# Gated linear attention: decay groups bounded by zeros, full-precision products, two buffers and a new order of the work

## The diff under test

The decays are now cut at group borders by zeros that lie in two `dec` buffers (set once by GpSimd; ScalarE writes only between them), so the window tables and GpSimd's products with them go. Five groups of 16 rows remain, at rows 0, 16, 32, 64 and 96, with zero weights in the gaps. Keys x queries and masked scores x values become single fp32 matmuls; projections and gates stay in three parts. The block of late queries and early keys uses 48 rows, and the block of early queries and late keys isn't computed. `qs`, `ks` and `dec` have two buffers. TensorE, ScalarE and VectorE get a new order. `am` is now 128 x 384.

```diff
-KG = 16; NG = 7; GR = NG * KG
+GROUPS = (0, 16, 32, 64, 96)
+CROSS = 48
+NEAR = (64, 96)
+GR = 112
+AM = 3 * P
...
-def decay_windows():            # six tables of 112 x 256
+def decay_starts():             # two tables of 112 x 256
+    w = np.zeros((GR, 2, S), np.float32)
+    for g, ref in ((0, 64), (1, 192), (2, 128)):
+        r = slice(KG * g, KG * g + KG)
+        w[r, 0, ref] = 1.0
+        w[r, 1, ref - 1] = 1.0
+    for h in range(2):
+        w[NEAR[h]:NEAR[h] + KG, 0, 64 * h::P] = GROW
...
 # GpSimd
-            def g_low_x(n, u):   # val_lo = gx - val_hi
...
-            def g_windows(n):    # qwn, kwn, dq, dk: four products with win
...
+            pool.memset(dec, 0.0).then_inc(s_gc, 1)
+            pool.memset(fk, 0.0).then_inc(s_gc, 1)
 # TensorE
             def g_products(n):
-                for t in range(TB):
-                    keys = slice(P * t, P * t + P)
-                    i = mm3(pe, pair_a[:, 0, S * t:S * t + S], qk_hi[:, 1, keys], qk_lo[:, 1, keys],
-                            qk_hi[:, 0, :], qk_lo[:, 0, :], True, True)
+                for at, rows, k, q in ((0, GR, 0, 0), (P, CROSS, 0, 1), (2 * P, GR, 1, 1)):
+                    k, q = slice(P * k, P * k + P), slice(P * q, P * q + P)
+                    i = pe.matmul(pair_a[:, 0, at:at + P], qk[0:rows, 1, k], qk[0:rows, 0, q], start=True, stop=True)
...
             def g_output(n, u):
-                            i = mm3(pe, out_bank(u, q)[:, cols], am_hi[:, t, tok], am_lo[:, t, tok],
-                                    val_hi[:, u, t, cols], val_lo[:, u, t, cols], False, part == 1 and t == q)
+                            tok = slice(P * (q + t), P * (q + t) + P)
+                            i = pe.matmul(out_bank(u, q)[:, cols], am[:, tok], val[:, u, t, cols], start=False,
+                                          stop=part == 1 and t == q)
...
                 def period(n, u, ...):
-                    if nxt:
-                        g_project(n + 1, 1 - u)
-                        g_values(n + 1, 1 - u)
                     if prev:
                         g_output(n - 1, 1 - u)
                     if cur:
                         g_gate_in(n, u)
                     if nxt2:
                         g_turn(n + 2, u)
+                    if nxt:
+                        g_project(n + 1, 1 - u)
                     if cur:
                         g_products(n)
+                    if nxt:
+                        g_values(n + 1, 1 - u)
 # ScalarE
             def g_activate(n, u):
...
-                act.activation(dec, dt, ACT.Copy, bias=0.5, scale=-0.5).then_inc(g_.de, 1)
+                for rows, cut in (((0, 32), P), ((32, CROSS), 0), ((NEAR[0], GR), 64)):
+                    to, of = dec[rows[0]:rows[1], u], dt[rows[0]:rows[1]]
+                    if cut:
+                        to, of = (v.rearrange("p (w s) -> p w s", s=cut)[:, :, 1:] for v in (to, of))
+                    i = act.activation(to, of, ACT.Copy, bias=0.5, scale=-0.5)
+                i.then_inc(g_.de, 1)
-            def g_high_qk(n):    # qk_hi
-            def g_high_am(n):    # am_hi
...
                 def period(n, u, ...):
-                    if prev:
-                        g_high_am(n - 1)
                     if prev2:
                         g_normalise(n - 2, u)
                     if nxt2:
                         g_norm(n + 2, u)
-                    if nxt:
-                        g_activate(n + 1)
-                    if cur:
-                        g_high_qk(n)
                     if prev:
                         g_squares(n - 1, 1 - u)
-                    if nxt:
-                        g_high_x(n + 1, 1 - u)
-                        g_high_values(n + 1, 1 - u)
                     if nxt2:
                         g_high_turned(n + 2, u)
                     if prev:
                         g_gate(n - 1, 1 - u)
+                    if nxt:
+                        g_high_x(n + 1, 1 - u)
+                        g_activate(n + 1, 1 - u)
+                        g_high_values(n + 1, 1 - u)
 # VectorE
             def g_scans(n, u):
+                dve.tensor_tensor_scan(fq, dec[:, u], win[:, 0], 0.0, ALU.mult, ALU.add).then_inc(g_.sf, 1)
+                dve.tensor_tensor_scan(fk[0:CROSS, S - 2::-1], win[0:CROSS, 1, S - 2::-1], dec[0:CROSS, u, S - 1:0:-1],
+                                       0.0, ALU.add, ALU.mult).then_inc(g_.sb, 1)
             def g_decayed(n, u):
-                dve.reciprocal(fk[0:64], fq[0:64]).then_inc(g_.rc, 1)
+                for h in range(2):
+                    near = slice(NEAR[h], NEAR[h] + KG)
+                    f, t = (v[near].rearrange("p (t h s) -> p h t s", h=2, s=64)[:, h] for v in (fk, fq))
+                    i = dve.reciprocal(f, t)
...
-            def g_low_qk(n):     # qk_lo
-            def g_low_am(n):     # am_lo
-            def g_low_values(n, u):   # val_lo
...
                 def period(n, u, ...):
                     if prev:
                         g_masked(n - 1)
-                    if cur:
-                        g_scans(n)
-                    if prev:
-                        g_low_am(n - 1)
                     if nxt3:
                         g_stats(n + 3, 1 - u)
                     if cur:
-                        g_decayed(n)
-                        g_low_qk(n)
+                        g_scans(n, u)
+                        g_decayed(n, u)
+                    if nxt2:
+                        g_low_turned(n + 2, u)
                     if prev:
                         g_mean_square(n - 1)
-                    if nxt:
-                        g_low_values(n + 1, 1 - u)
-                    if nxt2:
-                        g_low_turned(n + 2, u)
```

More of the change, by code:

```diff
@@ L51 @@
 KG = 16
-NG = 7
-GR = NG * KG
+GROUPS = (0, 16, 32, 64, 96)
[3 more added lines that the diff above has]
+AM = 3 * P
 GROW = 2.0 ** 60
@@ L124, in spline_features @@
             np.ascontiguousarray(moments.astype(np.float32)))
-def decay_windows():
-    w = np.zeros((GR, 6, S), np.float32)
-    run, start, krun, kstart, qwin, kwin = (w[:, n] for n in range(6))
-    for g in range(4):
+def decay_starts():
+    w = np.zeros((GR, 2, S), np.float32)
+    for g, ref in ((0, 64), (1, 192), (2, 128)):
         r = slice(KG * g, KG * g + KG)
[L138 to L150, removed]
+        w[r, 0, ref] = 1.0
+        w[r, 1, ref - 1] = 1.0
+    for h in range(2):
+        w[NEAR[h]:NEAR[h] + KG, 0, 64 * h::P] = GROW
     return w
 def build(nc, x, a_wq, a_wk, a_wv, a_wo, b_wq, b_wk, b_wog, b_wig, g_weight, cpw_in, psi_in, feat_in, mom_in,
-          windows, out):
+          starts, out):
     outer = ExitStack()
@@ L246, in build @@
             in_lo = sb("in_lo", [P, LAG, 2 * S], F32R, ft)
-            causal01 = sb("causal01", [P, TB, S], F32, ft)
+            causal01 = sb("causal01", [P, AM], F32, ft)
             gw_row = sb("gw_row", [P, D], F32, ft)
-            win = sb("win", [GR, 6, S], F32, ft)
-            val_hi = sb("val_hi", [P, 2, TB, 2 * D], F32R, ft)
-            val_lo = sb("val_lo", [P, 2, TB, 2 * D], F32R, ft)
+            win = sb("win", [GR, 2, S], F32, ft)
+            val = sb("val", [P, 2, TB, 2 * D], F32, ft)
             gT_hi = sb("gT_hi", [P, 2, CT, S], F32R, ft)
             gT_lo = sb("gT_lo", [P, 2, CT, S], F32R, ft)
[L256 to L259, removed]
             junk = sb("junk", [P, D], F32, ft)
@@ L275, in build @@
         qk = gwork(2, GR)
-        qs, kt, ks, dt, dec, qwn, kwn, dq, dk, fq, fk = (gwork(1, GR)[:, 0] for _ in range(11))
+        am = am.rearrange("p t k -> p (t k)")[:, 0:AM]
+        qs, ks, dec = (gwork(2, GR) for _ in range(3))
+        kt, dt, fq, fk = (gwork(1, GR)[:, 0] for _ in range(4))
         wdx = nc.dram_tensor("wdx", [INTER + 1, D], F32, kind="Internal").ap()
@@ L371, in gla_semaphores @@
             f.bn, f.mv, f.nm, f.ve, f.xl = own("bn", 2), own("mv", 2), own("nm"), own("ve"), own("xl")
[L372 to L377, removed]
+            f.sf, f.rc, f.sb, f.qd, f.kd = own("sf"), own("rc"), own("sb"), own("qd"), own("kd")
+            f.am, f.vs = own("am"), own("vs")
+            f.dve = [f.bn, f.mv, f.nm, f.ve, f.xl, f.sf, f.rc, f.sb, f.qd, f.kd, f.am, f.vs]
+            f.rs, f.mr = own("rs"), own("mr")
             f.rr, f.mu, f.res = own("rr"), own("mu", 2), own("res")
-            f.pool = [f.rs, f.mr, f.gl, f.w, f.rr, f.mu, f.res]
+            f.pool = [f.rs, f.mr, f.rr, f.mu, f.res]
             f.xn, f.xh, f.gh, f.qs, f.kt, f.ks = own("xn", 2), own("xh"), own("gh"), own("qs"), own("kt"), own("ks")
-            f.dt, f.de, f.qkh, f.amh = own("dt"), own("de"), own("qkh"), own("amh")
+            f.dt, f.de = own("dt"), own("de")
             f.wh, f.sq, f.rm, f.gs = own("wh"), own("sq", 2), own("rm", 2), own("gs")
-            f.act = [f.xn, f.xh, f.gh, f.qs, f.kt, f.ks, f.dt, f.de, f.qkh, f.amh, f.wh, f.sq, f.rm, f.gs]
+            f.act = [f.xn, f.xh, f.gh, f.qs, f.kt, f.ks, f.dt, f.de, f.wh, f.sq, f.rm, f.gs]
```

(132 more changed lines are left out.)

## The program it belongs to

```python
def reference(x, ...):                      # x: 16 x 256 x 256, float32
    x = x + attn_a(layernorm(x), ...)       # causal softmax attention, 16 heads
    x = x + ffn(layernorm(x), ...)          # weights rebuilt from spline control points
    x = x + attn_b(layernorm(x), ...)       # gated linear attention: the change acts here
    return x + ffn(layernorm(x), ...)

def attn_b(x, Wq, Wk, Wog, Wig, g_weight):  # key width K = 16, value width 256
    k = sigmoid(x @ Wk.T)
    q = silu(x @ Wq.T) * K ** -0.5
    g = log_sigmoid(-k)
    # S = exp(g_t)[:, None] * S + k_t[:, None] * x_t[None, :];  o_t = q_t @ S
    o = scan(q, k, x, g)
    go = o @ Wog.T + x @ Wig.T
    return o * rsqrt(mean(o * o) + 1e-5) * g_weight * go * sigmoid(go)
```

## The kernel as it stood

| | before |
|---|---|
| median of 3 runs | 972.94 us (972.71 to 973.38) |
| the profiled execution | 969.64 us |
| its span in the trace | 967.9 us |
| mean granted TensorE clock | 0.951 |
| PE busy | 840.5 us (87%) |
| DVE busy | 690.2 us (71%) |
| ACT busy | 544.0 us (56%) |
| POOL busy | 402.8 us (42%) |

### Its profile

The page is one execution under the profiler, slowest core; times in us unless marked ns, Lnnn a source line. Parts: engine busy times, 40 slices in busy tenths (PEclk is TensorE's granted clock), DMA queues, the critical chain, the costliest instruction groups (busy, mean ns, idle before and its releaser), DMA issues.

```text
span 967.9 us, 21849 instructions
## 1 busy us (share of the span) xinstructions
PE 840.5 (87%) x7444; PEld 721.2 (75%) x7444; DVE 690.2 (71%) x1317; ACT 544.0 (56%) x1064; POOL 402.8 (42%) x465
## 2 busy tenths in 40 slices
PE   4599899999999977899999997877777569999997
PEld 4477677777777755788888887776676558888887
DVE  7567777777778763677776668888889536776765
ACT  3156455554555544666666655666665346666664
POOL 3922223222232242222223327899998543233220
PEclk9689999999999997999999998899999779999999
DMA  5946756667566530000000000000000000000001
GB/s 178 118 77 89 133 82 97 90 96 96 84 95 83 84 63 19 17 1 1 0 0 2 1 1 1 1 0 0 0 0 1 1 1 23 24 22 22 22 24 44
DMA packets 33752, 41.00 MB, mean 42 GB/s; under 512 B 4319, under 2 KB 25216, under 8 KB 33648
## 3 DMA queue, kind: packets, MB, share of 16 engines
q1 hardware_dynamic: 33690, 40.20, 25.0%
HBM read 9.25 MB, written 5.24 MB: 15 GB/s over the span
## 4 chain that ended last, share of the span: by engine, by line
PE 37%; DVE 26%; ACT 14%; issue 12%; POOL 4%; SPq 2%; DMA 2%; DVEq 1%; ACTq 1%; POOLq 0%
DVE inter L1771 6%; PE bank L406 5%; PE pair_a L840 5%; PE bank L408 4%; PE bank L407 4%; ACT stk L1389 4%; ACT gact L1394 4%; PE bank L854 3%; PE bank L1040 3%; PE pair_b L809 3%; DVE spline L1838 3%; DVE am_lo L1857 2%; DVE in_lo L1776 2%; DVE st L1745 2%; PE bank L867 2%
## 5 line engine op out<-in xcount | busy, mean ns | idle before, releaser
L583 POOL TENSOR_SCALAR_AFFINE_SELECT prob<-prob 128x512 f32<-128x512 f32 x128 | 82.0, 641 | 213.7 <-ACT prob L1265 213.7
L1265 ACT ACTIVATE prob<-pair_a 128x768 f32<-128x768 f32 x128 | 103.6, 809 | 96.1 <-PE pair_a L840 95.0
L1776 DVE TENSOR_TENSOR in_lo<-inter,in_hi 128x512 fp32r<-128x512 f32 x128 | 98.8, 772 | 78.7 <-ACT in_hi L1402 78.1
L406 PE MATMUL bank<-wd_hi,in_hi 128*128 128x256 f32 x512 | 147.4, 288 | 8.1 <-DVE X L1782 6.6
L408 PE MATMUL bank<-wd_hi,in_lo 128*128 128x256 f32 x512 | 142.9, 279 | 0.0
L407 PE MATMUL bank<-wd_lo,in_hi 128*128 128x256 f32 x512 | 142.6, 279 | 0.0
L1402 ACT ACTIVATE in_hi<-inter 128x512 fp32r<-128x512 f32 x128 | 80.9, 632 | 95.1 <-DVE inter L1771 95.1
L1618 DVE TENSOR_REDUCE mx<-pair_b 128x6 f32<-128x768 f32 x124 | 118.1, 952 | 18.6 <-PE pair_b L821 16.9
L1771 DVE TENSOR_TENSOR inter<-gact,pair_b 128x512 f32<-128x512 f32 x128 | 87.6, 684 | 49.6 <-ACT gact L1394 43.7
L406 PEld LDWEIGHTS bank<-wd_hi,in_hi 128*128 128x128 f32 x512 | 96.7, 189 | 16.3 <-issue 5.8
L407 PEld LDWEIGHTS bank<-wd_lo,in_hi 128*128 128x128 f32 x512 | 97.1, 190 | 3.6
(11 more groups left out here) (242 smaller groups left out, 2340.8 us busy)
## 6 DMA issues: line engine op xcount, KB each, us to landing
stack<-stage SPq DMA_DIRECT2D x192, 128.0 KB, 4.7
result<-X SPq DMA_DIRECT2D x8, 512.0 KB, 2.9
X<-in_attn_a_x SPq DMA_DIRECT2D x14, 256.0 KB, 5.0
stack<-mrow SPq DMA_DIRECT2D x128, 4.0 KB
wdx<-spline SPq DMA_DIRECT2D x1, 1024.0 KB
wd_lo<-wdx SPq DMA_DIRECT2D x16, 64.0 KB
spline<-factor_basis SPq DMA_DIRECT2D x1, 1008.0 KB, 6.8
win<-decay_windows SPq DMA_DIRECT2D x1, 672.0 KB, 7.5
```

The lines of the kernel that those rows point to most:

```text
L406: pe.matmul(dst, l_hi, r_hi, start=first, stop=False)
L1265: act.activation(prob[:, p % 4], pair_a[:, :, P:4 * P], ACT.Exp, scale=DK ** -0.5).then_inc(a_e, 1)
L1776: dve.tensor_tensor(in_lo[:, m % LAG, :], inter[:, m % 2, :], in_hi[:, m % LAG, :].bitcast(F32), ALU.subtract).then_inc(f_.il, 1)
```

## Expected

VectorE was taken to bound the steady periods; its 7.5 us left, TensorE's 6.5 to 8.2 and hops gave about 9.0 us against 11.8. Saving 2.8 us in some 15 periods, 42 us, gave 931 us, range 914 to 949.

## Timing with the edit

Run time went down by 5.3%.

| | before | after |
|---|---|---|
| median | 972.83 us (968.55 to 973.38, 4 runs) | 920.30 us (918.52 to 921.88, 4 runs) |
| ratio, 95% interval | | 0.9474 (0.9451 to 0.9496) |
| the profiled execution, its span | 969.64, 967.9 us | 921.88, 920.1 us |
| mean granted TensorE clock | 0.951 | 0.963 |
| DVE, ACT, POOL busy | 690.2, 544.0, 402.8 us | 645.0, 542.2, 324.6 us |

The gain of 52.5 us lies in the changed stage. Three marks on VectorE divide it in each trace: its last residual of the first ffn, its first and last mask of scores, and its first gate product of the second ffn.

The account below looks back on a forecast made before the run.

Parts of the forecast that it names:

- VectorE sets the pace before, with 10.1 of 11.8 us busy, and the rest is mostly waits for ScalarE's high parts: Steady periods of gated linear attention before the change: VectorE busy 10.09 of 11.82 us, otherwise mostly waiting for ScalarE.
- The change takes 4.3 us off VectorE and leaves 7.5: VectorE, per period: low parts of masked scores, queries and keys, and values go, with two waits; 4.3 of 11.8 us.
- drop out: GpSimd in the steady periods: it loses five operations and no longer matters for the pace.
- The reciprocal keeps its price, 1.74 us: VectorE, per period: two reciprocal calls over 128 elements a row cost the same 1.74 us as one over 256.
- TensorE needs 6.5 to 8.2 us: TensorE, per period: 36 remaining split matmuls 4.3 us, transposes 0.4, nine fp32 matmuls 1.8 to 3.5.
- two to four times: TensorE's new fp32 matmuls: assumed time per column relative to fp32r, giving 1.8 to 3.5 us a period.
- ScalarE comes to about 7: ScalarE, per period: from 7.49 us busy to about 7, losing two copies but writing decays in three pieces.
- With the hops between engines about 9.0 us a period: Steady period after the change: hops in the ring of projection, activation, scans, products and mask bring it to about 9.0 us.
- ScalarE's activation, last in its order, may hold up the scans: Rival, steady periods: scans wait for activation after TensorE's late projection; 12.3 us a period, 980 us; chance of slower 0.05.

## Looking back

### Why the prediction had the direction and most of the size, and where it missed

The measured time is 920.3 us; 931 was predicted, 914 to 949 the range. The main cause of the gain is the loss of the splits: with the masked scores x values and keys x queries in single fp32 matmuls, and nothing else changed, the kernel took 936.1 us against 970.9 before, 35 of some 50 us. With the decay groups bounded by zeros and the two buffers as well, which free GpSimd, it took 924.5 us (12 us more); the new order on top brings it to 920.3 (4 us more; the intervals of the last two overlap, and the traces give the stage 164.6 and 159.7 us). These shares hold for this sequence of steps, as the parts overlap: with GpSimd's window products alone left out of the kernel before, 20 us came.

- "VectorE sets the pace before, with 10.1 of 11.8 us busy, and the rest is mostly waits for ScalarE's high parts." The chain did run through VectorE, but the claim was incomplete. Part of the busy time was a wait for GpSimd. With GpSimd's window products alone left out, VectorE's subtraction for the masked scores fell from 1.61 to 0.69 us and its first scan from 1.42 to 0.68, the period from 11.82 to 10.16, the time from 970.5 to 950.7 us. With that subtraction alone left out instead, the time fell only to 960.9, because the second scan then took 2.86 us instead of 0.69 beside GpSimd in every second period. In these cases VectorE's operation had started during a GpSimd operation and ended 0.54 to 0.55 us after it. The Trainium skill's page "SBUF — State Buffer", section "Who interferes with whom", says that a VectorE instruction with two SBUF inputs contends with a GpSimd instruction that reads SBUF, over a shared port pair that is an exclusive lock. The traces agree: the scans and the subtraction have two SBUF inputs, and the mask, which reads one input from PSUM, took 0.68 us in every kernel with 512 columns, beside GpSimd too. Two inputs are not the only case, though: an operation with one SBUF input of two elements a row grew from 0.16 to 1.26 us beside a GpSimd product.
- "The change takes 4.3 us off VectorE and leaves 7.5." VectorE is busy 7.2 to 7.3 us a period after, but that the sum came out is in part luck. It carried over a first scan that held a wait for GpSimd (1.42 us; 0.69 after, 0.7 us too much). In return a product of queries and decays, left unchanged at 0.35 us, takes 1.01 us in the steady periods, because it now meets a GpSimd product (0.7 us too little; in the first two periods, where it doesn't, it takes 0.42 us). So GpSimd, at 5.7 us busy, sets no pace any more but does not quite "drop out".
- "The reciprocal keeps its price, 1.74 us." 1.91 us for the two calls, 16 partitions x 128 elements in place of 64 x 256: the price followed the elements in a row, not the partitions.
- "TensorE needs 6.5 to 8.2 us." It needs 8.34, just above that. An fp32 matmul of 256 columns takes 0.43 us against 0.118 for fp32r, 3.7 times as much, near the upper end of the two to four times that were assumed. One of 128 columns takes 0.35 us, not half of the other, so the three of them were sized too low: 1.06 us where the assumption gave at most 0.7. The Trainium skill's page "FP8 and Floating Point Precision", section "TensorE Precision Notes", has true FP32 make 4 passes through the array; the 3.7 measured here for 256 columns are close to that.
- "ScalarE comes to about 7." 7.25 us.
- "With the hops between engines about 9.0 us a period." This is the step that failed, as a size. The forecast put hops on top of TensorE's 6.5 to 8.2 us. The period is 8.34 us, TensorE's own work without a gap: masking twice on VectorE (0.56 us more a period) left the time at 919.7 us, and four matmuls fewer a period on TensorE gave 913.5 us. In the steady periods the hops cost nothing, because the new order puts other work between a product and the one that needs it; with the old order one of them opened again and a period took 0.7 us more. 0.66 us in 15 periods is 10 us, about the distance from 931 to 920. That match is partly luck. The middle of TensorE's range was 7.35 us, so a term 1 us too low took back more than half of hops that were 1.65 us too high, and 0.66 us was left. And of the measured gain the 15 periods gave 47.4 us, because the first and last of them were shorter before (10.2 and 10.0 us) and two late ones longer after (8.9 and 9.5 us), while 3.8 us came from the way into the stage, which the forecast put at nothing and which no run explains.
- "ScalarE's activation, last in its order, may hold up the scans." It didn't in the steady periods: the scan starts without a wait for it. With the old order on all three engines TensorE waited 0.6 us a period for the turned input, and the steady period was 9.03 us.

TensorE's granted clock rose from 0.90 between first and last mask to 1.00. It is no cause of its own. Before, some of the steady periods had a granted clock of 0.85 to 0.87, with TensorE busy 9.6 us, and others 1.00, with 8.3 us, and both kinds took 11.8 us. Without the window products it was 1.00 in all steady periods, with TensorE busy 8.0 of 10.16 us, and VectorE still set the period.

### What to carry to other kernels

A busy engine may be waiting: compare an operation's duration with its shortest in the same trace before it is put into a sum, and look for the other engine that works at that moment. Taking one such operation away can move the wait to the next (1.61 us removed, 0.27 gained). Taking work off the other engine can end the wait even where that work is not what the operations met: here it moved the two engines' operations apart in time (1.66 us gained). When splits into high and low parts are dropped, TensorE pays more (0.43 against 3 x 0.118 us), and it is worth that as long as the engines that make the parts are the ones that end last; afterwards TensorE is the bound and its order decides whether it is reached.

### What the runs showed of the hardware

- A VectorE operation that starts during a GpSimd operation can be recorded as busy until after that one's end: a scan over 48 x 256, 0.69 us, lasted 2.86 us beside a GpSimd subtraction and product in a row, a 128 x 512 subtraction 1.61 instead of 0.69 us, and an operation on 128 x 2 elements 1.26 instead of 0.16 us.
- An fp32 matmul shows as two records. At full clock, 128 x 128 weights and 256 columns take 0.43 us, 128 columns 0.35.
- In the kernel before, right after a TensorE wait of 1.7 us, the starts of fp32r matmuls of 256 columns were 0.12 us apart at a granted clock of 1.00 (619.76 to 620.60 us), and a microsecond later 0.21 us apart at a granted clock of 0.50, the level of 1.2 GHz (620.72 to 621.98 us):

```profile
620.36 0.28 PE L406 MATMUL bank<-gT_hi,wqk_hi 128*112 128x256 f32 x1
620.48 0.28 PE L407 MATMUL bank<-gT_lo,wqk_hi 128*112 128x256 f32 x1
...
621.34 0.42 PE L406 MATMUL pair_a<-wog_hi,gT_hi 128*128 128x256 f32 x1
621.55 0.42 PE L407 MATMUL pair_a<-wog_lo,gT_hi 128*128 128x256 f32 x1
```
